# Partition sums of the weight scales on TensorE instead of GpSimd, and a new order of the prologue

## The diff under test

V's and K's row sums of squares are summed over the partitions by an fp32 matmul of a 128x128 matrix of ones with the column of row sums, into a bank of PSUM that the output uses later. VectorE takes the power of two of the root by integer operations on the exponent, where GpSimd took a power of one half. Q's bound is no longer a root of squares: VectorE takes maxima of its four chunks, and the matmul adds the row maxima. Wo's bound and that of the first batch's context are sums of row maxima by the same matmul, where they were maxima over all partitions. The context is loaded and split before x. The transposes of the context go out between V's and K's loads, those of x between K's and Q's. All four maxima of Wo lie in steps 0 and 2 of the first batch. The value tiles are interleaved one by one with K's splits and squares, GpSimd makes the last low split of Q, and Wo's splits come one step later on ScalarE.

```diff
@@ -291,8 +293,8 @@
                 wait(sp, y_out, NT * (b + 1))
                 sp.dma_start(x1_tiles[b], resid[:, :, :]).then_inc(x1_out, 16)
 
-            def load_weight(n):
-                for c in range(CHUNKS):
+            def load_weight(n, chunks=range(CHUNKS)):
+                for c in chunks:
                     if n == "q":
 
                         sp.wait_ge(whi_done, c + 1)
@@ -376,6 +378,9 @@
                     turn(b + 1, 1)
                 if live(b, i, 1):
                     turn_probs(NH * b + i - 1)
+                if first(b) and i == 2:
+                    load_wo(4)
+                    load_wo(5)
                 if first(b) and i in (4, 6):
                     load_wo(4 + i // 2)
                 if i == 4 and b + 2 < NB:
@@ -390,22 +395,22 @@
                     load_resid(b)
                 prepare(NH * b + i)
 
+            load_c(0)
             load_x(0)
-            load_c(0)
             sp.dma_start(gsb[:, 0:1], gate.rearrange("(a n) -> a n", a=1).to_broadcast([P, 1])).then_inc(gate_in, 16)
             load_weight("v")
+            turn(0, 1)
             load_weight("k")
+            turn(0, 0)
+            load_weight("q", range(2))
+            load_weight("q", range(2, CHUNKS))
             for s in range(2):
                 load_wo(s)
-            turn(0, 0)
-            turn(0, 1)
-            load_weight("q")
+            load_c(1)
             load_x(1)
-            for s in range(2, 6):
+            for s in range(2, 4):
                 load_wo(s)
-                if s == 3:
-                    load_c(1)
-                    load_resid(0)
+            load_resid(0)
             for b in range(NB):
...
@@ -416,9 +421,9 @@
         @block.gpsimd
         def _(pool):
             nc.gpsimd.memset(sh.magic[:, :], MAGIC).then_inc(sh.magic_done, 1)
-            nc.gpsimd.memset(power[:, 0:1], -0.5).then_inc(power_done, 1)
-            nc.gpsimd.memset(power[:, 1:2], 0.5).then_inc(power_done, 1)
-            pool.wait_ge(power_done, 2)
+            nc.gpsimd.memset(ones[:, :], 1.0).then_inc(ones_done, 1)
+            nc.gpsimd.memset(power[:, :], -0.5).then_inc(power_done, 1)
+            pool.wait_ge(power_done, 1)
...
@@ -437,15 +442,13 @@
                 wait_apart(pool, cmax_done, b + 1, pool_passed)
                 nc.gpsimd.partition_all_reduce(cmax[:, 1:2], cmax[:, 0:1], P, ALL_MAX).then_inc(call_done, 1)
 
-            def weight_bound(j):
-
-                pool.wait_ge(wmax_done, j + 1)
-                if ORDER[j] == "o":
-                    nc.gpsimd.partition_all_reduce(wall[:, j:j + 1], wmax[:, j:j + 1], P, ALL_MAX).then_inc(wall_done, 1)
-                else:
-                    nc.gpsimd.partition_all_reduce(wmax[:, j:j + 1], wmax[:, j:j + 1], P, ALL_ADD).then_inc(wtot_done, 1)
-                    pool.wait_ge(wtot_done, j + 1)
-                    nc.gpsimd.tensor_tensor(wall[:, j:j + 1], wmax[:, j:j + 1], power[:, 1:2], ALU.pow).then_inc(wall_done, 1)
+            def split_q_low(c):
+
+                pool.wait_ge(wlo_done, 2 * CHUNKS)
+                pool.wait_ge(whi_done, 2 * CHUNKS + c + 1)
+                nc.gpsimd.tensor_scalar(staged("q", c), staged("q", c), wscl[:, 2:3], None, ALU.mult).then_inc(wq_scaled, 1)
...
@@ -454,19 +457,17 @@
             def for_next(b):
 
                 ctxt_max(b + 1)
+                if b == 0:
+                    split_q_low(3)
                 for j in range(3):
                     if sh.scale_batch(j) == b:
                         weight_total_ffn(j)
                 x_rstd(b + 1)
                 split_x_low(b + 1)
 
-            ctxt_max(0)
             x_rstd(0)
             split_x_low(0)
-            for j in range(4):
-                weight_bound(j)
-            for_next(0)
-            for b in range(1, NB - 1):
+            for b in range(NB - 1):
                 for_next(b)
...
@@ -493,17 +494,13 @@
 
                 n = ORDER[j]
                 act.wait_ge(w_in[n][c], 16)
-                if n == "q":
-                    junk = Ps[:, :, :, :, :].rearrange("p b a t k -> p (b a t k)").bitcast(BF16)
-                    act.wait_ge(wsq_done, CHUNKS * j + c)
-                else:
-                    junk = w_sb[n][:, HI, c * CW:(c + 1) * CW].bitcast(BF16)
+                junk = w_sb[n][:, HI, c * CW:(c + 1) * CW].bitcast(BF16)
                 nc.scalar.activation(junk, w_f32[STAGE[n]][:, c * CW:(c + 1) * CW], ACT.Square, accum_out=wpart[:, j, c:c + 1]).then_inc(wsq_done, 1)
 
             def split_weight(j, c):
                 act.wait_ge(wscl_done, j + 1)
                 if j == 2:
-                    act.wait_ge(wlo_done, 2 * CHUNKS)
+                    act.wait_ge(wlo_done, CHUNKS + 2)
                 nc.scalar.activation(split_of(ORDER[j], HI, c), staged(ORDER[j], c), ACT.Copy, scale=wscl[:, j:j + 1]).then_inc(whi_done, 1)
 
             def split_wo(c):
@@ -511,31 +508,38 @@
                 act.wait_ge(wo_in[s % 2], 16 * (s // 2 + 1))
                 act.wait_ge(wscl_done, 4)
 
-                act.wait_ge(wlo_done, 2 * CHUNKS + c // 2 + 1)
+                if c < 2:
+                    act.wait_ge(wlo_done, 2 * CHUNKS + 1)
+                else:
+                    act.wait_ge(wlo_done, 2 * CHUNKS + 3)
                 nc.scalar.activation(wo_split(HI, c), wo_slot(s), ACT.Copy, scale=wscl[:, 3:4]).then_inc(wo_hi, 1)
 
+            split_c(0)
+            for c in range(CHUNKS):
+                weight_squares(0, c)
             split_x(0)
-            weight_squares(0, 0)
-            split_c(0)
-            for c in range(1, CHUNKS):
-                weight_squares(0, c)
             act.wait_ge(gate_in, 16)
             nc.scalar.activation(gsb[:, 1:2], gsb[:, 0:1], ACT.Tanh).then_inc(gate_tanh, 1)
             for c in range(CHUNKS):
                 split_weight(0, c)
-            for u in range(2):
-                weight_squares(1, 2 * u)
-                weight_squares(1, 2 * u + 1)
-                for t in range(NT):
-                    v_high(NT * u + t, u, t, (Vp, Op)[t])
-            for c in range(2):
-                weight_squares(2, c)
-            for c in range(CHUNKS):
-                split_weight(1, c)
-            for c in range(2, CHUNKS):
-                weight_squares(2, c)
-            for t in range(NT):
-                v_high(NT * 2 + t, 2, t, (Vp, Op)[t])
+
+            def first_v(tile):
+                v_high(tile, tile // NT, tile % NT, (Vp, Op)[tile % NT])
+
+            first_v(0)
+            weight_squares(1, 0)
+            first_v(1)
+            weight_squares(1, 1)
+            first_v(2)
+            weight_squares(1, 2)
+            first_v(3)
+            weight_squares(1, 3)
+            split_weight(1, 0)
+            split_weight(1, 1)
+            first_v(4)
+            split_weight(1, 2)
+            first_v(5)
+            split_weight(1, 3)
             for c in range(CHUNKS):
                 split_weight(2, c)
 
...
@@ -589,8 +593,8 @@
                         split_c(b + 1)
                     if i == 11:
                         split_x(b + 1)
-                if first(b) and i in (2, 4, 6, 8):
-                    split_wo(i // 2 - 1)
+                if first(b) and i in (3, 5, 7, 9):
+                    split_wo((i - 3) // 2)
                 prepare(NH * b + i)
 
...
@@ -641,7 +645,8 @@
                 nc.vector.tensor_reduce(cmax[:, 0:1], craw[:, :, :], AX.XY, ALU.max, apply_absolute_value=True).then_inc(cmax_done, 1)
 
             def ctxt_scale(b):
-                power_of_two(cmax[:, 1:2], cmax[:, 4:5], cmax[:, 2:3], cmax[:, 3:4],
+
+                power_of_two(Yp[1][:, 0:1] if first(b) else cmax[:, 1:2], cmax[:, 4:5], cmax[:, 2:3], cmax[:, 3:4],
                              (call_done, cclip_done, cexp_done, cscl_done), b + 1)
 
             def score_scale(b, par):
@@ -668,31 +673,56 @@
                 nc.vector.scalar_tensor_tensor(V[:, LO, t, cols], bank[:, :], PROJ_SCALE, V[:, HI, t, cols],
                                                ALU.mult, ALU.subtract).then_inc(v_lo, 1)
 
+            def q_max(c):
+                dve.wait_ge(w_in["q"][c], 16)
+                nc.vector.tensor_reduce(wpart[:, 2, c:c + 1], w_f32[STAGE["q"]][:, c * CW:(c + 1) * CW], AX.X, ALU.max,
+                                        apply_absolute_value=True).then_inc(qpart_done, 1)
+
             def wo_max(c):
                 dve.wait_ge(wo_in[c % 2], 16 * (c // 2 + 1))
                 nc.vector.tensor_reduce(wpart[:, 3, c:c + 1], wo_slot(c), AX.X, ALU.max, apply_absolute_value=True).then_inc(wpart_done, 1)
 
             def weight_total(j):
 
-                by_max = ORDER[j] == "o"
+                by_max = ORDER[j] in "qo"
                 if by_max:
-                    dve.wait_ge(wpart_done, CHUNKS)
+                    dve.wait_ge(qpart_done if ORDER[j] == "q" else wpart_done, CHUNKS)
                 else:
                     dve.wait_ge(wsq_done, (j + 1) * CHUNKS)
```

(128 more changed lines are left out.)

## What the kernel has to compute

```python
def _L0_xattn_ref(inputs_q, inputs_kv, Wq, Wk, Wv, Wo):      # H, HD = 16, 128; 16 batches of 256 rows, D = 512
    q = (inputs_q @ Wq).reshape(b, sq, H, HD) * (1.0 / np.sqrt(HD))
    k = (inputs_kv @ Wk).reshape(b, skv, H, HD)
    v = (inputs_kv @ Wv).reshape(b, skv, H, HD)
    scores = jnp.einsum('bqhd,bkhd->bhqk', q, k)
    attn = jax.nn.softmax(scores, axis=-1)
    ctx = jnp.einsum('bhqk,bkhd->bqhd', attn, v).reshape(b, sq, H * HD)
    return ctx @ Wo
x = x + jnp.tanh(g_xattn[0]) * _L0_xattn_ref(_layernorm(x, axis=-1), ctx_2048, Wq, Wk, Wv, Wo)
x = x + jnp.tanh(g_ffn[0]) * _L0_ffn_ref(_layernorm(x, axis=-1), w_gate, w_up, w_down, ln_weight)
```

## Where the time went without the edit

| quantity | before |
|---|---|
| time, median of 3 runs | 2195.45 us (2192.42 to 2196.92) |
| profiled execution, its own time | 2194.96 us |
| its span | 2193.2 us |
| TensorE busy | 2037.8 us, 93% |
| VectorE busy | 1524.6 us, 70% |
| ScalarE busy | 997.9 us, 46% |
| GpSimd busy | 337.7 us, 15% |
| moved by DMA in 0 to 10, 10 to 20, 20 to 30, 30 to 40 us | 242, 390, 387, 240 GB/s |
| TensorE busy in 0 to 40, 40 to 60, 60 to 100 us | 0, 10.12, 9.70 us |
| TensorE busy in 100 to 140, 140 to 170 us | 27.11, 30.00 us |
| TensorE's granted clock in 50 to 60, 60 to 70, 70 to 80, 80 to 90, 90 to 100 us | 1.00, 0.76, 0.55, 0.79, 0.50 |

### Profiler output for the unedited kernel

The page is one execution under the profiler, slowest core; times in us unless marked ns, Lnnn a source line. Parts: engine busy times, 40 slices in busy tenths (PEclk is TensorE's granted clock), DMA queues, the critical chain, the costliest instruction groups (busy, mean ns, idle before and its releaser), DMA issues. The chain is left out here.

```text
span 2193.2 us, 38794 instructions
## 1 busy us (share of the span) xinstructions
PE 2037.8 (93%) x13792; PEld 1345.5 (61%) x13824; DVE 1524.6 (70%) x3902; ACT 997.9 (46%) x2288; POOL 337.7 (15%) x388
## 2 busy tenths in 40 slices
PE   1389999999999999999999999999999959999997
PEld 0156777777777777777777777777777733333332
DVE  2577666666667676677777777777666648888884
ACT  4544344343343343443433434334333327777775
POOL 0000000000000000000000000000000017777774
PEclk9699999999999999999999999999999979999999
DMA  7433344444433444354544444554442443444443
GB/s 264 144 95 59 73 93 91 90 92 90 101 83 97 83 97 87 92 115 101 126 102 116 107 107 113 113 111 104 80 101 59 104 128 68 99 108 103 105 96 79
DMA packets 522964, 223.53 MB, mean 102 GB/s; under 512 B 469936, under 2 KB 474032, under 8 KB 522672
## 3 DMA queue, kind: packets, MB, share of 16 engines
q1 hardware_dynamic: 522800, 221.36, 43.6%
HBM read 87.03 MB, written 23.07 MB: 50 GB/s over the span
## 5 line engine op out<-in xcount | busy, mean ns | idle before, releaser
L546 ACT ACTIVATE QK<-ps 128x512 f16<-128x512 f32 x256 | 152.9, 597 | 967.3 <-PE ps L877 967.3
L888 PE MATMUL ps<-w_v,xcT 128*128 128x512 f16 x1536 | 377.1, 383 | 71.3 <-DVE w_v L691 48.5
L877 PE MATMUL ps<-xcT,w_q 128*128 128x256 f16 x3072 | 378.5, 273 | 20.7 <-DVE w_q L691 20.7
L877 PE MATMUL ps<-xcT,w_k 128*128 128x256 f16 x3072 | 377.8, 273 | 0.0
L923 PE MATMUL ps<-w_o,OT 128*128 128x512 f16 x1536 | 375.9, 381 | 0.0
L877 PEld LDWEIGHTS ps<-xcT,w_q 128*128 128x128 f16 x3072 | 301.1, 98 | 110.8 <-DVE w_q L691 21.2
L877 PEld LDWEIGHTS ps<-xcT,w_k 128*128 128x128 f16 x3072 | 300.9, 98 | 35.1
L777 DVE SCALAR_TENSOR_TENSOR QK<-ps,QK 128x512 f16<-128x512 f32 x256 | 176.8, 691 | 194.7 <-ACT QK L546 194.7
L554 ACT ACTIVATE Pf<-ps,nb_,bscl 128x256 f32<-128x256 f32 x512 | 283.6, 562 | 40.6 <-DVE nb_ L757 40.2
L888 PEld LDWEIGHTS ps<-w_v,xcT 128*128 128x128 f16 x1536 | 149.8, 99 | 208.6 <-issue 69.2
L923 PEld LDWEIGHTS ps<-w_o,OT 128*128 128x128 f16 x1536 | 151.0, 98 | 180.6 <-issue 3.5
(11 more groups left out here) (107 smaller groups left out, 1870.0 us busy)
## 6 DMA issues: line engine op xcount, KB each, us to landing
xraw<-in_x_dram SPq DMA_DIRECT2D x16, 512.0 KB, 4.2
craw<-in_ctx_dram SPq DMA_DIRECT2D x16, 512.0 KB, 3.8
VO<-in_L_xattn_Wo_dram SPq DMA_DIRECT2D x8, 1024.0 KB, 6.1
resid<-in_x_dram SPq DMA_DIRECT2D x16, 512.0 KB, 4.2
PT<-Ps SPq DMA_TRANSPOSE x512, 2.5
x<-resid SPq DMA_DIRECT2D x16, 512.0 KB, 3.0
VO<-in_L_ffn_w_gate_dram SPq DMA_DIRECT2D x32, 256.0 KB, 3.0
VO<-in_L_ffn_w_up_dram SPq DMA_DIRECT2D x32, 256.0 KB, 2.9
```

Source lines behind the costliest of these rows:

```text
L877: done = nc.tensor.matmul(QKp[i % 2][:, side * S:(side + 1) * S], w[:, pw, kt, i * P:(i + 1) * P], xcT[:, par, side, pm, kt, :], start=(kt ...
L888: done = nc.tensor.matmul(bank[:, :], xcT[:, par, 1, pm, kt, t * P:(t + 1) * P], w_view["v"][:, pw, kt, group * 512:(group + 1) * 512], st ...
```

## On the chip

Faster: a run takes 1.0% less time than it did.

The kernel after takes 2172.13 us (2171.18 to 2174.54), where the kernel before took 2193.93 us in the same session: ratio 0.9899, 95% interval 0.9884 to 0.9913, 21.8 us less. The profiled execution took 2171.31 us, its span is 2169.5 us. Busy times of the whole hardly tell the two apart (TensorE 2049.5 us, VectorE 1535.7 us, GpSimd 343.6 us); most of the difference lies in the first 140 us.

A forecast was written before the change was run, and what follows sets the result against it. TensorE was taken to bound the kernel from step 5 of the first batch, waiting on a serial chain before that. Gains of 23 + 13 less 3 given back make 33 us: 2195.5 to 2162.5, predicted 2163 us, between 2154 and 2173.

The forecast's parts named there:

- Direction and mechanism: Prologue: taking GpSimd's reductions off the serial chain ahead of Q's first projection makes the kernel faster, chance 0.96.
- The start of the value tiles: Prologue: V's scale near 21 us, first value tile near 25 us, 23 us earlier.
- The first projection of Q: From first value tile to Q's first projection: 41 us where there were 54, 13 us more gained.
- What the first batch gives back: First batch, VectorE setting the pace: Wo's maxima (9 us, half new) less one low split (2.35 us), about 3 us lost.
- The other side: First batch: GpSimd's reduction, two 128x2048 operations and held loads stall VectorE and TensorE; 33 us eaten, 2202 us; slower: 0.02.

## Looking back

### Why the prediction was right, and where its sum was wrong

**Main cause.** The kernel is 21.8 us faster because the sums over partitions, and the roots behind them, left GpSimd. With that alone, in the old order, the kernel took 2168.75 us (ratio 0.9879); with the new order alone it took 2196.05 us (ratio 1.0006). In the kernel before, V's total began at 34.58 us, GpSimd's root of the sum was ready at 43.3 us and the scale at 43.9; in the kernel after, total, matmul and scale take from 20.45 to 22.2 us, and the matmul itself 0.59 us. That is 7.6 us less behind the total. The larger part, 14.1 us, is that the total itself comes earlier, as the context's scale and x's normalization no longer wait for GpSimd's first reduction. It ran at 14.91 us; the power behind it began at 22.81 us, and in the kernel after at 7.81 us. With the sums alone, in the old order, 13.8 of these 14.1 us were there.

Sums and roots of V and K were moved together in every run, so their shares are not known. With GpSimd's reductions put back under the new order, V's and K's, each with a root behind it, cost VectorE 20.3 and 8.7 us of waiting, and Q's without one 0.6 us. So taking the root alone off GpSimd may bring part of the gain; no run tried it.

**Direction and mechanism: right.** The forecast was 2163 us, between 2154 and 2173 us; the measured 2172.13 us lies at the upper edge of that range, as one term was far off. It is inside by 0.9 us, where the kernel's own times spread over 3.4 us: that it fell inside is luck.

**The start of the value tiles: right.** Forecast were about 25 us and 23 us gained; it was 26.76 us and 21.7 us gained.

**The first projection of Q: right.** Forecast were 66 us and 36 us gained; it was 68.34 us and 34.3 us gained. One row was misread, with no term resting on it: of the 18.1 us that TensorE was said to lose between value tiles ahead of this projection, 4.5 us were a wait in the first batch, at 135.11 us. VectorE's maxima of Q took 2.27 to 2.29 us each, and from the first value tile to here 41.6 us passed where 41 had been counted.

**What the first batch gives back: wrong.** It was put at 3 us: half of Wo's maxima new there, less one low split, which by its own figures (4.5 less 2.35) makes 2.2. By the first output matmul 13.2 us had gone (34.3 - 21.1). Three things were mis-sized.
- All four maxima of Wo were new work on VectorE's path, not half. In the kernel before the first three were taken in the prologue, and the last lay behind the score constants, where VectorE waits for ScalarE anyway. In the kernel after they stand between a projection and its softmax, 8.9 us. With the first pair put into a gap of the prologue the kernel took 2167.78 us, with all four out of the first batch 2164.04 us: 4.3 and 8.1 us less.
- The low split handed to GpSimd was counted as 2.35 us saved, and by the account of VectorE's time it saved nothing. GpSimd's two operations, 5.44 and 4.08 us, held two short VectorE operations until they ended, 3.3 us. With the split back on VectorE both took 0.23 and 0.16 us again, but the kernel took 2175.86 us, 3.7 us more by the medians with overlapping intervals; from the first projection of Q to the first output matmul it took 0.7 us more. So by the traces handing the split over was worth 0.7 us in this stage and not 2.35.
- 2.7 us are further idle time of VectorE. Of these, 1.9 us are TensorE's clock, which the forecast left out: in step 3 of the first batch a projection and the scores took 4.01 us at a granted clock of 0.50, and 2.13 us one step later at 1.00. Ahead of them TensorE had idled 7.07 us, as Wo's matmul holds its queue until VectorE has the maxima. Taking that hold away brought nothing by itself: with the matmul three groups of matmuls later the projection started 7.8 us earlier and the kernel took 2171.82 us, 0.3 us less. VectorE came 2.5 us earlier to the operation that GpSimd holds, and waited there.

**What the order does.** It removes the wait for the context's transpose (with the sums alone the first value tile is at 39.12 us, here at 26.76) and brings the first projection of Q forward from 76.66 to 68.34 us. The first batch takes that back: the first output matmul is at 111.2 us with the sums alone and at 116.5 us with both. In time the two differ little (ratios 0.9879 and 0.9899, intervals overlapping): the new order adds nothing on top of the sums as long as Wo's maxima stand in the first batch. With all four maxima out of it, the new order and the sums took 2164.04 us, 4.7 us less than the sums alone; the single times do not overlap (2163.67 to 2164.78 and 2167.19 to 2171.78), the intervals of the ratios just do.

**The other side.** Feared was that GpSimd's first reduction and its two large operations stall the first batch until nothing is left. The stall by the two operations came, at 3.3 us; the reduction delayed no one visibly, and of the loads held behind the transposes the trace shows one short wait, 2.1 us of VectorE for the first chunk of Q's matrix. The 2202 us named for this case did not follow from it: with all 33 us eaten the time is 2195.5 us.

### What to carry to other kernels

Look which engine sets the pace in the stage that work is moved into, not only in the one it leaves: here 9 us of maxima went from a stage where VectorE had gaps to one where it had few, and cost 8.1 us. A sum over partitions of one column went well on TensorE, which was idle: 1.6 us from the end of the total to the scale with the root on VectorE, against 9.2 us with sum and root on GpSimd. Before handing work to an idle GpSimd, add up which short VectorE operations will run beside it.

### What the runs showed of the hardware

GpSimd stands idle at most changes between a reduction over partitions and an elementwise operation, in time that the profile calls "issue": 7.46 us ahead of V's root in the kernel before (8.15 and 10.20 us ahead of the other two), 9.17 and 7.42 us around V's sum with the order alone, and 8.6 us between the context's maximum (82.24 us) and the reduction (90.85 us) in the kernel after. A change back to a reduction did not always show: V's and K's reductions in the kernel before, at 34.88 and 61.79 us, started 0.1 us after their input was there. The Trainium skill, "GPSIMD Engine Reference", section "2.1 Instruction dispatch", states a load of about 6 us at the first call of a freshly loaded kernel, with no instruction to see in the profile. The gaps here, 5.9 to 10.2 us in the first 160 us of all traces, also show no instruction and are of that size and longer; that such loading is their cause was not isolated.

A VectorE operation can stand until a GpSimd operation ends: 0.17 us became 4.70 us with all maxima moved, with the end at 96.73 us where GpSimd's ended at 96.71. It befell TENSOR_SCALAR operations of two columns and more (128x2 and 128x256) with source and result in SBUF. Those of one column beside the same GpSimd operation (98.67 to 99.31 us in the kernel after) kept their 0.14 to 0.21 us. The row maximum from PSUM (101.59 us) took its usual 0.69 us, and the low half of the projection (104.38 us) 0.69 us; with Wo's matmul later in the queue that low half stood behind a held TENSOR_SCALAR and its record is 1.82 us long, with the same end at 103.38 us. The Trainium skill, "SBUF — State Buffer", section "Who interferes with whom", says that `tensor_scalar` can, in some of its modes, take the port pair shared with GpSimd, that whoever comes second is blocked for the whole instruction, and that `tensor_reduce` never contends on this chip; by that rule, the traces agree.

From the first to the last output matmul the three kernels with Q's last low split on VectorE take 1648.9, 1649.1 and 1649.4 us, the five others 1646.1 to 1646.6 us. The traces account for this by two things. TensorE's records are at the lower clock for 6.1 to 6.9 us of this stretch in the three and 0.8 to 4.8 us in the five: the first six output matmuls take 2.77 us in each of the three and 1.61 to 2.15 us in the others. And TensorE is idle for 10.0 to 10.3 us in the three and 8.5 to 10.0 us in the five, a good part of it behind the transposed probabilities at the end of the attention (5.3 us in the kernel before, 3.7 us in the kernel after). Less that idle time and half of the time at the lower clock, all eight take 1635.3 to 1635.8 us. Why these waits fall as they do, no run examined. They are also why the kernel with the sums alone, 5.3 us ahead of the whole change at the first output matmul, is 2.4 us ahead at the last.
